# Transposing the activations on TensorE and VectorE instead of by DMA, with the wait before the Wo transpose narrowed

**Trace summary.** The page is one execution under the profiler, slowest core; times in us unless marked ns, Lnnn a source line. Parts: engine busy times, 40 slices in busy tenths (PEclk is TensorE's granted clock), DMA queues, the critical chain, the costliest instruction groups (busy, mean ns, idle before and its releaser), DMA issues.

```text
span 9823.2 us, 69970 instructions; the slowest of 8 cores (9757.6 to 9823.2 us)
## 1 busy us (share of the span) xinstructions
PE 5599.0 (57%) x25379; PEld 2462.6 (25%) x25728; DVE 3709.2 (38%) x2800; ACT 2348.8 (24%) x2280; POOL 1237.9 (13%) x552
## 2 busy tenths in 40 slices
PE   0000008766612657666764766677486667747779
PEld 0000003221102622211362321136231123623334
DVE  0000001776710224667512476752246776221122
ACT  0000000555510003555400355540035554000000
POOL 0000000322200001222200122220012232000000
PEclk9999999888856879888887988888798888878889
DMA  9999764000056342001044200103420010332221
GB/s 109 119 157 128 160 149 133 13 18 18 9 141 176 145 130 77 18 17 35 26 144 131 78 18 18 35 26 138 134 82 18 18 35 18 138 111 79 76 77 69
DMA packets 820115, 790.00 MB, mean 80 GB/s; under 512 B 706625, under 2 KB 773186, under 8 KB 777282
## 3 DMA queue, kind: packets, MB, share of 16 engines
q1 hardware_dynamic: 813570, 663.85, 22.6%
q0 software_dynamic: 6208, 121.64, 9.7%
HBM read 582.00 MB, written 260.05 MB: 86 GB/s over the span
## 4 chain that ended last, share of the span: by engine, by line
PE 45%; ACT 12%; DVE 11%; DMA 9%; another core or an unknown queue 8%; issue 8%; SPq 7%; ACTq 0%; DVEq 0%; POOLq 0%
PE PA L178 45%; ACT ebuf L171 10%; SPq L164 7%; DVE z L171 6%; DVE acc L171 4%; DMA wqT_s<-slab 2%; DMA woT_s<-slab 2%; DMA x1b_s<-z 1%; DMA z<-x_in 1%; DVE attnb L171 1%; ACT qraw L171 1%; ACT z L171 1%; DMA slab<-vc_in,idx 1%; ACTq L158 0%
## 5 line engine op out<-in xcount | busy, mean ns | idle before, releaser
L171 ACT ACTIVATE ebuf<-PA,konst 128x1024 bf16<-128x1024 f32 x2048 | 2195.4, 1112 | 1174.7 <-PE PA L178 1152.7
L171 DVE TENSOR_TENSOR acc<-acc,ebuf 128x1024 f32<-128x1024 f32 x1408 | 2308.8, 1686 | 356.3 <-ACT ebuf L171 335.6
L178 PE MATMUL PA<-xcar,slab 128*128 128x512 bf16 x4009 | 908.0, 381 | 2006.5 <-DMA slab<-wqT_s 2002.1
L178 PE MATMUL PA<-ebuf,kvw 128*128 128x512 bf16 x4005 | 1279.6, 400 | 613.6 <-ACT ebuf L171 597.1
L171 POOL TENSOR_TENSOR accg<-accg,ebuf 128x1024 f32<-128x1024 f32 x448 | 1149.8, 2566 | 1944.3 <-ACT ebuf L171 1944.3
L178 PE MATMUL PA<-qTar,kvw 128*128 128x512 bf16 x4007 | 1266.3, 400 | 6.8 <-issue 3.0
L178 PE MATMUL PA<-slab,xcar 128*128 128x256 bf16 x8192 | 904.5, 274 | 380.2 <-DMA slab<-woT_s 376.1
L178 PE MATMUL PA<-kvw,xcar 128*128 128x512 bf16 x4014 | 889.1, 382 | 381.1 <-DMA xcar<-x1b_s 376.7
L171 DVE TENSOR_TENSOR rt<-PA,sing 128x512 bf16<-128x512 f32 x128 | 88.5, 692 | 2499.7 <-PE PA L178 2499.7
L178 PEld LDWEIGHTS PA<-xcar,slab 128*128 128x128 bf16 x4096 | 401.8, 98 | 2469.1 <-issue 2013.8
L178 PEld LDWEIGHTS PA<-slab,xcar 128*128 128x128 bf16 x8192 | 806.1, 98 | 483.8 <-issue 386.4
(11 more groups left out here) (34 smaller groups left out, 1250.8 us busy)
## 6 DMA issues: line engine op xcount, KB each, us to landing
slab<-wqT_s SPq DMA_DIRECT2D x128, 1024.0 KB, 4.8
slab<-woT_s SPq DMA_DIRECT2D x64, 2048.0 KB, 8.2
wq_s<-wq_in POOLq DMA_DIRECT2D x4, 8192.0 KB, 230.8
wo_s<-wo_in POOLq DMA_DIRECT2D x4, 8192.0 KB, 224.9
wqT_s<-slab SPq DMA_DIRECT2D x32, 1024.0 KB, 8.5
kvw<-vg_s SPq DMA_DIRECT2D x32, 1024.0 KB, 5.4
woT_s<-slab SPq DMA_DIRECT2D x32, 1024.0 KB, 7.4
z<-x_in SPq DMA_DIRECT2D x16, 2048.0 KB, 8.0
```

Of the source, the lines that this page charges most:

```text
L171: getattr(e, m)(*a, **kw2).then_inc(c.h, 1))
L178: e.matmul(o, l, r, start=st, stop=sp).then_inc(c.h, 1))
```

**Starting point.**

| what | us |
|---|---|
| time, median of 3 runs (lowest to highest) | 9823.91 (9815.24 to 9824.74) |
| the profiled execution: its time; span of its slowest core | 9824.74; 9823.2 |
| busy: TensorE / VectorE / ScalarE | 5599.0 / 3709.2 / 2348.8 |
| TensorE's waits for `slab` from wqT_s (once in each P1), 4 in all | 2002.1, the first of them 1447.4 |
| TensorE's waits for `xcar` from x1b_s (once for each group of P4), 4 in all | 376.7, the longest 188.7 |
| TensorE's one wait for `slab` from woT_s, before the first P3 | 376.1 |
| store of a row tile of z as x1b_s, median from issue to landing, 16 in all | 10.8 |

**Computes.**

```python
def attn(x):                      # 32 query heads, 8 kv heads, head dim 128
    q = (x @ Wq.T) -> heads, rotary embedding
    K, V = k_cache[block_table], v_cache[block_table]    # 4096 keys, 8 kv heads
    ctx = softmax(q @ K.T / sqrt(128)) @ V
    return ctx @ Wo.T

def ffn(x):                       # one int8 block of 512 rows, used 8 times
    return x @ broadcast(kernel, 8).reshape(4096, 4096)

x = layernorm(x + attn(x))
x = layernorm(x + ffn(x))
```

**Patch.** A new function, `emit_xT_build`, takes the place of the 32 DMA transposes at the head of P1 and of each group of P4. For each of four row chunks of 128 rows it loads 128x4096 as it lies into the third or the fourth quarter of `slab` (1 MB), and for each of the 32 column blocks TensorE multiplies the 128x128 block, as the stationary operand, by an identity matrix into one of eight PSUM slots, from which VectorE copies it to its place in `xcar`. TensorE's products then wait for the last of the 128 copies. Beside that, the wait ahead of the transpose of Wo is changed from all of TensorE's work so far to the last readers of `slab`.

```diff
@@ -96,6 +96,7 @@
     konst_c = nc.inline_tensor(
         np.tile(np.array([[-CSHIFT, EPS, 0.0, 0.0]], dtype=np.float32), (128, 1)),
         name="konst_c").ap()
+    ident_c = nc.inline_tensor(np.eye(128, dtype=ml_dtypes.bfloat16), name="ident_c").ap()
 
     sbt = nc.alloc_sbuf_tensor
     qTar = sbt("qTar", [128, NH * TG], BF16)
@@ -116,6 +117,7 @@
     oner = sbt("oner", [1, 128], F32)
     prot = sbt("prot", [128, 128], BF16)
     konst = sbt("konst", [128, 4], F32)
+    idn = sbt("idn", [128, 128], BF16)
     mean = sbt("mean", [128, 1], F32)
     var2 = sbt("var2", [128, 1], F32)
     varv = sbt("varv", [128, 1], F32)
...
@@ -187,6 +190,7 @@
     DMA("sync", sK, oner[:, :], ones_row)
     DMA("sync", sK, prot[:, :], prot_c)
     DMA("sync", sK, konst[:, :], konst_c)
+    DMA("sync", sK, idn[:, :], ident_c)
     k_all = DMA("sync", sK, idx[:, :], bt_in.rearrange("(b p) -> p b", p=128),
                 allow_slow_non_contiguous=True)
 
@@ -278,6 +282,45 @@
     last_zq = 0
     last_zg = 0
     qtar_war = 0
+    xt_evac_last = 0
+    tp_slot_free = [0] * 8
+    slab_free_q23 = [0, 0]
+
+    def emit_xT_build(src_rows_ap, stage_ready_extra=None):
+        nonlocal xt_evac_last
+        W("tensor", sACT, tail_free_act)
+        W("tensor", sACT, max(spsum_free))
+        W("tensor", sACT, max(qpsum_free))
+        W("tensor", sDVE, tail_free_dve)
+        W("tensor", sDVE, ctx_evac_done)
+        W("tensor", sDVE, max(rpsum_free))
+        if p3_psum_free:
+            W("tensor", sDVE, max(p3_psum_free.values()))
+        W("tensor", sK, k_all)
+        stage_done = [0, 0]
+        for rc in range(4):
+            par = 2 + rc % 2
+            W("sync", sPE, slab_free_q23[rc % 2])
+            if stage_ready_extra is not None:
+                W("sync", stage_ready_extra[0], stage_ready_extra[1])
+            stage_done[rc % 2] = DMA("sync", sST[rc % 2],
+                                     slab[:, par * 4096:(par + 1) * 4096],
+                                     src_rows_ap[rc * 128:(rc + 1) * 128, :])
+            stage = slab[:, par * 4096:(par + 1) * 4096]
+            W("tensor", sST[rc % 2], stage_done[rc % 2])
+            for dc in range(32):
+                slot = dc % 8
+                W("tensor", sDVE, tp_slot_free[slot])
+                tpv = MM(PA[:, slot * 512:slot * 512 + 128],
+                         stage[:, dc * 128:(dc + 1) * 128], idn[:, :],
+                         start=True, stop=True)
+                W("vector", sPE, tpv)
+                tp_slot_free[slot] = OP(
+                    "vector", sDVE, "tensor_copy",
+                    xcar[:, dc * TG + rc * 128:dc * TG + (rc + 1) * 128],
+                    PA[:, slot * 512:slot * 512 + 128])
+            slab_free_q23[rc % 2] = sPE.v
+        xt_evac_last = sDVE.v
 
     def phase_p1(g):
         p3max = max(p3_psum_free.values()) if p3_psum_free else 0
@@ -289,13 +332,11 @@
         cs_all = DMA("sync", sCS, sing[:, :], sin_in[:, g * TG:(g + 1) * TG])
         if g == 0:
             W("sync", sGX0, x0_cast)
+            W("sync", sGSt, gath_all)
         else:
             W("sync", sGX, x_cast_all)
-        xt_all = 0
-        for dc in range(32):
-            xt_all = DMA("sync", sXT, xcar[:, dc * TG:(dc + 1) * TG],
-                         x16[g * TG:(g + 1) * TG, dc * 128:(dc + 1) * 128],
-                         transpose=True)
+        W("sync", sQ, wT_built)
+        emit_xT_build(x16[g * TG:(g + 1) * TG, :])
         for jblk in range(NH):
             par = jblk % 2
             W("sync", sQ, wT_built)
@@ -305,7 +346,7 @@
                        wqTs[jblk, :, :, :])
             qp = PA[:, par * TG:(par + 1) * TG]
             W("tensor", sJS[par], c_js)
-            W("tensor", sXT, xt_all)
+            W("tensor", sDVE, xt_evac_last)
             W("tensor", sACT, qpsum_free[par])
             W("tensor", sDVE, p3max)
             for dc in range(32):
@@ -558,11 +600,8 @@
             W("sync", sGZ, x1b_all)
             W("sync", sQ, last_zq)
             W("sync", sPE, sPE.v)
-            xt_all = 0
-            for ic in range(32):
-                xt_all = DMA("sync", sXT, xcar[:, ic * TG:(ic + 1) * TG],
-                             x1b[g * TG:(g + 1) * TG, ic * 128:(ic + 1) * 128],
-                             transpose=True)
+            W("tensor", sDVE, max(p4_free))
+            emit_xT_build(x1b[g * TG:(g + 1) * TG, :])
             for rt in range(NRT):
                 rows = slice(g * TG + rt * 128, g * TG + (rt + 1) * 128)
                 W("sync", sQ, last_zq)
@@ -600,7 +639,8 @@
         phase_p1(g)
         phase_p2(g)
         if not woT_built:
-            W("sync", sPE, sPE.v)
+            W("sync", sPE, max(slab_free))
+            W("sync", sPE, max(slab_free_q23))
             wT_built = build_wT(wo16, woTs, 256, wo_cast_all)
             woT_built = True
         phase_p3(g)
```

More of the change, by code:

```diff
@@ L132, in build_nc @@
              "sCOL0", "sCOL1", "sZX", "sGX", "sGX0", "sGG", "sGW", "sGZ", "sGF",
-             "sVR", "sWB0", "sWB1", "sWB2", "sWB3",
+             "sVR", "sWB0", "sWB1", "sWB2", "sWB3", "sST0", "sST1",
              "sPE", "sDVE", "sACT", "sPL")
@@ L143, in build_nc @@
     sWB = [C["sWB0"], C["sWB1"], C["sWB2"], C["sWB3"]]
+    sST = [C["sST0"], C["sST1"]]
     sVR = C["sVR"]
     dma_ctrs = [sQ, sK, sGSt, sXT, sCS, sJS[0], sJS[1], sKV[0], sKV[1],
-                sCOL[0], sCOL[1], sZX, sGX, sGX0, sGG, sGW, sGZ, sGF, sVR] + sWB
+                sCOL[0], sCOL[1], sZX, sGX, sGX0, sGG, sGW, sGZ, sGF, sVR] + sWB + sST
     def E(eng, fn):
```

**After the run.** New time over old: 0.9642, so faster.

The changed kernel takes 9470.54 us against 9824.32 (medians of ten executions each); the ratio is 0.9642, with a 95% interval of 0.9631 to 0.9653. The profiled execution took 9469.62 us, with a span of 9468.1 on its slowest core, core 4; the granted clock averages 0.886 on that core, 0.872 on core 0 before.

A forecast was written before the change was run, and what follows sets the result against it. TensorE's idle time before the first P3 and at the heads of P1 and P4 groups was taken to set the end. 9824 - 255 for the earlier build + 15 for eight builds = 9584 us, range 9540 to 9665.

The forecast's parts named there:

- the narrowed wait: Ahead of the transpose of Wo: the build starts about 264 us earlier, beside the last quarter of P2; minus 255 us.
- contention: In the last quarter of P2, beside the early transpose of Wo: 8 us taken off the gain.
- the exchange: At the eight heads of P1 and P4: P1 about even, some 4 us lost per P4 group; 15 us added.
- the pace of the copies: VectorE's 128 copies per build in P1 and P4: 0.33 us each with the handover, 42 us a build.
- handover: Between TensorE and VectorE in each build: raises a copy from an estimated 0.29 us to 0.33.
- The load of the first chunk: At the head of each build: one 1 MB load ahead of the copies, about 5 us.
- one of these stores: In P1: VectorE must wait for the store of x1b, 10.8 us long, so the copies end near 3540, against 3542.
- the strongest way to the other side: In the builds: slots fail to hide the handover, 90 us a build, 360 in all, ending at 9930; slower given 0.03.
- What the old way cost: DMA transposes at the heads: 55 us from issue to first product in P1, 43 in P4.

**Why the direction was right and the size was not.**

The main cause of the 352 us is the narrowed wait: with it alone the kernel took 9560.7 and 9570.1 us beside 9834.4 and 9835.8 of the kernel before. The prediction had this part right, mechanism and size. It read that the queue which issues the transpose of Wo sat for 263.6 us waiting for the end of attention, although the buffer it needed was long free, and put the gain at 255 us, 8 us less than that wait, taken off for contention. The stretch from the first product of the first P1 to the first product of the first P3 became 262.0 us shorter on the slowest core, and TensorE's wait in it, for the first slab of the transposed Wo, 261.6 (376.1 to 114.5). There was no contention to be seen: with the DMA share up from 0.04 to 0.79 beside attention, the stretch from 2482 to 2750 us, the last quarter of the first P2, held the same work of every engine (TensorE 181.8 and 181.6 us, VectorE 189.4 and 190.9, ScalarE 140.8 and 140.5).

The step that failed is the exchange of DMA transposes for multiplications by an identity on TensorE and copies on VectorE. Such a build, the 128 blocks at the head of one P1 or of one group of P4, was held to be even in P1 and a loss of 4 us in each group of P4, 15 us to add over all eight. It is a gain: with the transposes on TensorE alone, and the old wait, the kernel took 9730.6 and 9748.9 us, 95 less by the means. Counted from the first product of one phase to the first product of the next, the stretches with the three later heads of P1 became 13.3, 13.9 and 12.1 us shorter and those with the four of P4 8.0, 11.0, 12.2 and 11.8, 82 us together. The rest of the 89 us behind the first P3 lies in the three later passes through P1's products and attention (1.6, 3.2 and 1.5) and at the end (0.6); its cause is open. The wrong sign of this term did not touch the direction of the whole: the narrowed wait gives about three times as much, and the exchange helped.

The mis-sized term is the pace of the copies. The prediction took a copy of 128 columns to last 0.29 us, read from the durations of larger ones, and added a handover: 0.33 us each, 42 us for 128. The duration was close (277 ns on the mean), but the copies run into each other. One starts every 0.198 us, and 128 take 25.4 us. With each copy issued twice, 256 took 50.8 us, 0.198 us each again, and with each multiplication issued twice the copies still took 25.8 us. So VectorE sets the pace of a build, at the distance between starts and not at the duration; 16.6 us in each of eight builds, some 133 us, were charged that are not spent. With the copies at 25.4 us the prediction's own 48 us for a head of P4 become 31, and 30.9 were measured in the second group, where the DMA transposes had taken 43.3. The Trainium skill ("VectorE: DVE Perf Modes", section "The DRAIN you can't avoid") says that an operation does not start until the pipe of the one before is empty, and adds that one which is not held starts earlier; the trace agrees with the addition, with starts 198 ns apart under durations of 277 ns.

Two smaller points. The load of the first chunk was put at 5 us; it is 5.0 in the second group of P4, but 14.2 in the second P1, where the two stores of the last row tile (2 MB and 1 MB), issued within the 2 us ahead of it, move at the same time; that they are the cause was not tested. The prediction had let VectorE wait for one of these stores instead, which puts the first copy 9.4 us behind the issue of the load; it came 14.5 us behind it. So P1 gained some 13 us and not the 16.6 of the faster copies. And the strongest way to the other side, a ring of slots that does not hide the handover, did not come about: in the second group of P4 the 128 copies followed each other at 0.198 us without a gap.

What the old way cost was read rightly: 32 DMA transposes of 512x128 are issued over 41.57 us in P4, 1.30 us each, and TensorE waits for the last. The Trainium skill ("VectorE: DVE Perf Modes", section "The three transpose paths") gives 1309 ns for a DMA transpose of one 128x128 block; here 1.30 us is the distance between transposes of four such blocks each, while by the page's figure, one block after the other, a build of 128 would have taken an estimated 168 us, so the measurement decides.

**What to carry to other kernels.**

A queue that waits for all of an engine's work, where the buffer it needs has other, earlier readers, gives away the stretch between them, here 262 us; look for the longest wait of the issuing queue and ask what it protects. For a run of many small operations on one engine, take the distance from start to start, not the duration plus a handover: on VectorE it was 0.198 us under a duration of 0.277. Price the two halves of a change apart, and measure them apart; here they added up within the scatter of the runs (270 and 95 us alone, 352 together).

**What was not expected of the hardware.**

With twice the multiplications in the same 26 us, TensorE's granted clock was 0.89 of full speed in place of 0.50 (its lower level, 1.2 GHz), and the products behind the build began at full clock (1.00 in place of 0.80 over their first 8 us); the median from the first P3 to the end was 6592.9 us against 6600.0. That is one execution, on another chip, so the 7 us are not settled.
